# First loads and first lists of each engine put in another order, and the halves of the next batch's turned parts made on GpSimd

## The chip, the cores and the metric

The kernel runs on one core of a Trainium2 chip. The metric is the device time in microseconds of one launch. A core has five engines with a list of instructions each: TensorE (PE; its weight loads are shown apart as PEld), VectorE (DVE), ScalarE (ACT), GpSimd (POOL) and SyncE (SP), which here only issues DMAs. An engine takes its list strictly in order. Engines meet at semaphores that the kernel sets by hand, so an instruction that waits holds up all that stands behind it on its engine.

## The reference

Four batches of 512 tokens (width 512) attend to 1601 context rows (width 128) with 16 heads, and the result is added to the tokens. Then comes a layer of 8 experts of which each token takes two. Cut to what matters here:

```
def attention(hidden_q, kv_c, Wq, w_kc_q, w_kc_kv, W_qr, W_kr, Wo):   # hidden_q = layernorm(x)
    q_hk = (hidden_q @ Wq.T).reshape(B, S, H, K)
    q_big = rope(einsum('bshk,hkq->bshq', q_hk, w_kc_q))      # 384 wide
    kv_r = rope(kv_c)                                         # 1601 x 128
    q_r = einsum('bshq,hqr->bhsr', q_big, W_qr)               # 64 wide
    k_r = einsum('bld,hdr->bhlr', kv_r, W_kr)
    attn = softmax(einsum('bhsr,bhlr->bhsl', q_r, k_r))
    ctx_c = einsum('bhsl,bld->bhsd', attn, kv_r)
    return einsum('bhsd,hkd->bhsk', ctx_c, w_kc_kv).reshape(B, S, H * K) @ Wo.T
x = x + attention(layernorm(x), ctx_512, ...)
x = x + experts(layernorm(x))                                 # router, top 2 of 8, silu, projection, rms norm
```

## The kernel before

Products are kept near fp32 accuracy by splitting each factor into two halves: `hi` is the factor rounded to fp32r, and `lo` is the factor less `hi`. A product is three matmuls, hi x hi, hi x lo and lo x hi. So every operand of TensorE has to be made twice: a copy with rounding (`hi`, mostly on ScalarE) and a subtraction (`low`, on VectorE or GpSimd).

**Heads.** `head(at)` is written out once for each engine and is called 65 times, for the 64 pairs of batch and head and one round that only finishes. A head takes four groups of 128 queries. For each, TensorE makes the scores (`score_bank`), VectorE their maxima, ScalarE the exponentials `e`, TensorE turns them (`turn_bank`), ScalarE and VectorE make the halves `eT_hi` and `eT_lo`, and TensorE multiplies by the values (`ctx_bank`). Between these stand the steps of the next head's queries, all of which go through one PSUM bank, `item_bank`: `chain_a`, `chain_b` in three pieces, each followed by `chain_rope` on VectorE and `rope` on GpSimd, and `chain_c`.

**The next batch's parts.** In batches 0 to 2, the heads 2 to 13 also prepare one part each of the next batch's inputs, 12 parts in all. Eight are turned: four parts of 128 tokens (heads 2 to 5) and four groups of up to 512 rotated context rows (heads 7, 9, 11, 13). Each is in `next_in` in SBUF, TensorE turns it into `item_bank` (`turn_part`, line 715), ScalarE makes the high half of it into `ahead[0]` (`part_hi`), VectorE the low half into `ahead[1]` (`part_low`), and `part_taken` holds TensorE's next use of `item_bank` until then. SyncE stores both halves (`store_part`) near the end of the head. In the heads 6, 8, 10 and 12, here called rotating heads, GpSimd instead rotates up to 512 context rows in place (`rotate_part`, lines 484 to 490), ScalarE makes their high half (`values_hi_part`, ahead of the third group's exponentials) and GpSimd, at the end of its list for the head, their low half (`values_low_part`). The last group of rows has 128 columns in `next_in` and not 512.

**The start.** Before head 0 nothing is there to overlap with. The first batch's tokens are normed and turned in four groups (`first_inputs(0)` to `(3)`), each turned group is halved on ScalarE and VectorE (`inputs_hi`, `inputs_low`, buffers `xnT`), then `chain_a(0)` needs all four, `chain_b(0, m)` follows with the context's four groups turned in between (`first_inputs(4)` to `(7)`, buffers `kvT`), and then the first keys and `chain_c(0)`. VectorE rotates the context in whole (`rope_keys_crossed`, `rope_keys_straight`, `rope_keys_sums`). SyncE issues the first loads in one queue; the second head's loads wait for the first head's buffers (`load_keys(1)` for `wk_lo`, `load_query(1)` for `qa_ready`). The order of each engine's first list is written out by hand behind its functions, and these lists are the first thing that the change touches.

Of the kernel before, what the change touches and what calls it, by code (L numbers as in the profile page):

```python
# [21 lines left out]
P = 128  # L22
# [6 lines left out]
ST = S // P  # L29
# [85 lines left out]
def attention(nc, mem, sem, x, kv, w_first, w_keys, w_fold, fold_o, rope_q, rope_k, x1_dram, x1_stored,  # L115
# [104 lines left out]
    kr_ready, kr_hi, kr_lo = sem("kr_ready"), sem("kr_hi"), sem("kr_lo")  # L220
    first_kr_hi, first_kr_lo = sem("first_kr_hi"), sem("first_kr_lo")
    a_placed, b_placed = sem("a_placed"), sem("b_placed")
# [6 lines left out]
    kv_mult, kv_roped, kv_hi, kv_lo = sem("kv_mult"), sem("kv_roped"), sem("kv_hi"), sem("kv_lo")  # L229
    pro_turned, pro_hi, pro_lo = sem("pro_turned"), sem("pro_hi"), sem("pro_lo")  # L230
    wq_hi, wq_lo, wo_hi, wo_lo = sem("wq_hi"), sem("wq_lo"), sem("wo_hi"), sem("wo_lo")
    wr_hi, wr_lo = sem("wr_hi"), sem("wr_lo")
# [11 lines left out]
    with nc.Block() as block:  # L244

        @block.sync
        def _(sp):
            one = lambda t, h: t[bass.ds(h, 1)].rearrange("a p n -> (a p) n")

            def load_tokens():  # L250
                sp.dma_start(x_next[:], x[0].rearrange("(t p) d -> p t d", p=P)).then_inc(x_in, 16)

            def load_table():
                sp.dma_start(trig_k[:], rope_k).then_inc(rotary_in, 16)
# [55 lines left out]
            def load_query(n):  # L310
                if n > 0:
                    sp.wait_ge(qa_ready, n)
                sp.dma_start(wq_in[:], w_first[n % H][:, 0:D]).then_inc(wq_loaded, 16)

            def load_rotary(n):
                if n > 0:
                    sp.wait_ge(qb_ready, n * 3)
                    sp.wait_ge(wr_lo, n * 2)
                sp.dma_start(wr_in[:], w_first[n % H][:, D:WK]).then_inc(wr_loaded, 16)
# [89 lines left out]

            load_tokens()  # L410
            sp.wait_ge(pad_ready, 1)
            load_values()
            load_table()
            sp.dma_start(cos_q[:], rope_q[0]).then_inc(tables_in, 16)
            sp.dma_start(sin_q[:], rope_q[1]).then_inc(tables_in, 16)
            load_query(0)
            load_rotary(0)
            load_keys(0)
            load_fold(0)
# [14 lines left out]
        def _(pool):  # L434
# [56 lines left out]

            def values_low_part(b, g):
                k, made = len(GROUPS[g]), (b - 1) * 4 + g
                pool.wait_ge(kv_hi, 1 + made + 1)
                low(ahead[1][:, 0:k, :], next_in[:, 0:k, :], ahead[0][:, 0:k, :]).then_inc(kv_lo, 1)

            def head(at):
                n = at.n
                if at.has(1):
                    rotary_low(n + 1)  # L500
                if at.has(-1):
                    pool.wait_ge(wo_hi, n)
                    low(wo[1][:], wo_in[:], wo[0][:]).then_inc(wo_lo, 1)
                rotates = at.part is not None and at.part >= ST and (at.part - ST) % 2 == 0
                if rotates:
                    rotate_part(at.next_batch, (at.part - ST) // 2)
                if at.has(1):
                    rope(n + 1, 0)
                    rope(n + 1, 1)
                if at.has(2):  # L510
                    keys_low(n + 2, at.p)
                if at.has(1):
                    rope_low(n + 1, 0)
                    rope(n + 1, 2)
                    rope_low(n + 1, 1)
                    rope_low(n + 1, 2)
                if at.has(2):
                    first_low(n + 2)
                if rotates:
                    values_low_part(at.next_batch, (at.part - ST) // 2)  # L520

# [11 lines left out]
        def _(pe):  # L533
# [184 lines left out]
            def part_taken(b, g):  # L718
                pe.wait_ge(pro_lo, b * 8 + g + 1)

# [147 lines left out]
        def _(act):  # L868
# [73 lines left out]

            def part_hi(b, g):
                act.wait_ge(pro_turned, b * 8 + (g + 1))
                u = g if g < 4 else 2 * g - 3
                if (b - 1) * PARTS + u > 0:
                    act.wait_ge(part_stored, ((b - 1) * PARTS + u) * 32)
                k = KD if g < 4 else len(GROUPS[g - 4])
                hi(ahead[0][:, 0:k, :].rearrange("p k c -> p (k c)"), item_bank[:, 0:k * P]).then_inc(pro_hi, 1)

            def values_hi_part(b, g):
                k, made = len(GROUPS[g]), (b - 1) * 4 + g
                act.wait_ge(kv_roped, 2 + (made + 1) * 2)
                hi(ahead[0][:, 0:k, :], next_in[:, 0:k, :]).then_inc(kv_hi, 1)

# [12 lines left out]
            def head(at):  # L968
# [52 lines left out]
                if at.turns() is not None:  # L1021
                    part_hi(nb, at.turns())
                if at.last_in:
# [14 lines left out]
                turned(1, 3)  # L1038
                if at.part is not None and at.turns() is None:
                    values_hi_part(nb, (at.part - ST) // 2)  # L1040
                if after:
# [22 lines left out]

            norm_root(0, std, var)
            query_weights_hi(0, True)
            key_weights_hi(0, 0)
            for g in range(4):
                inputs_hi(g)
            act.wait_ge(qa_ready, 1)  # L1070
            hi(qk[0][:], item_bank[:]).then_inc(qa_hi, 1)
            rotary_weights_hi(0, True)
            key_weights_hi(1, 1)
            query_weights_hi(1)
            inputs_hi(4)
            inputs_hi(5)
            inputs_hi(6)
# [15 lines left out]
        def _(dve):  # L1093
# [33 lines left out]
            def first_keys_lo(n, b, two, c, bank):  # L1127
                lo, width, _ = CHUNKS[c]
                for p in (0, 1):
                    own, other = slice(p * R, (p + 1) * R), slice((1 - p) * R, (2 - p) * R)  # L1130
                    if p == 0:
                        dve.wait_ge(first_kr_hi, b * 4 + (c + 1))
                    else:
                        dve.wait_ge(kr_hi, n * 2 + (c + 1))
                    low(kr[two][p][other, lo:lo + width], bank[own, 0:width],
                        kr[two][p][own, lo:lo + width]).then_inc((first_kr_lo, kr_lo)[p], 1)

# [103 lines left out]

            def part_low(b, g):
                dve.wait_ge(pro_hi, b * 8 + (g + 1))
                k = KD if g < 4 else len(GROUPS[g - 4])
                flat = lambda t: t[:, 0:k, :].rearrange("p k c -> p (k c)")
                low(flat(ahead[1]), item_bank[:, 0:k * P], flat(ahead[0])).then_inc(pro_lo, 1)

            def inputs_low(g):
# [13 lines left out]
            def head(at):  # L1262
# [49 lines left out]
                turned(0, 1)  # L1312
                if at.turns() is not None:
                    part_low(nb, at.turns())
                maximum(1, 1)
# [62 lines left out]
            norm_first()  # L1378
            rope_keys_crossed()
            rope_keys_straight()  # L1380
            for g in range(4):
                inputs_low(g)
            rope_keys_sums()
# [690 lines left out]
```

## Time and profile before

| | |
|---|---|
| median of 3 runs | 2411.51 us (2408.7 to 2412.17) |
| the profiled execution's own time | 2408.88 us |
| its span, first to last instruction | 2407.1 us |
| PE busy, share of the span | 95% |
| PEld | 86% |
| DVE | 84% |
| ACT | 70% |
| POOL | 39% |
| span before head 0's first scores | 54.6 us |
| heads 0 to 63 | about 30 to 34 us each |
| after head 63's last scores | about 324 us |

The span and the shares are of the profiled execution, whose own time has 1.8 us beyond the span. A row of the timeline gives start, duration, engine, line, operation, what it writes and reads, and in brackets how long the engine stood idle before it and what released it. Matmuls overlap their neighbours in such rows, so what counts for TensorE is where the next one starts and whether idle time stands in the PEld rows.

### The profile page before, as it was taken

To read this page: it belongs to the slowest core of one execution; us is meant where nothing else is said; L and a number is where in the kernel's file an instruction comes from. 1 tells how busy PE (TensorE), PEld (TensorE's weight loads), DVE (VectorE), ACT (ScalarE), POOL (GpSimd) and SP (SyncE) were. 2 spreads that over 40 slices of the span, in tenths; PEclk is the share of its full clock that TensorE was granted. 3 is DMA by queue.
4 is the path that set the end of the run, shared out by engine and by line. 5 is a ranking of instruction groups with operands and counts; after the bars stand their busy time and mean duration, and the time that the engine had idled before them with its cause. 6 is when DMAs were issued, how large, how long until landed. Compare 5 with 4: busy or idle time off the path is not lost. (4 is left out here: it accounts for less than half of the span.)

```text
span 2407.1 us, 42650 instructions
## 1 busy us (share of the span) xinstructions
PE 2296.3 (95%) x14520; PEld 2065.2 (86%) x14520; DVE 2031.7 (84%) x3986; ACT 1674.1 (70%) x4320; POOL 943.9 (39%) x877
## 2 busy tenths in 40 slices
PE   4999999999999999999999999999999999867978
PEld 3788889888999999999999999999999999765866
DVE  5889889889999898889998889888898888764438
ACT  3777777777777777777777777777777777553436
POOL 1343444443334444443334444344333334133335
PEclk8999999999999999999999999999999999957989
DMA  3223332233333222234233222333122221363455
GB/s 131 66 81 86 93 95 81 75 126 103 101 84 88 77 81 72 64 117 133 69 84 84 80 80 67 112 93 92 52 58 52 58 58 46 119 246 110 162 173 177
DMA packets 138699, 230.10 MB, mean 96 GB/s; under 512 B 18356, under 2 KB 80952, under 8 KB 135672
## 3 DMA queue, kind: packets, MB, share of 16 engines
q1 hardware_dynamic: 132232, 204.57, 28.8%
q0 software_dynamic: 5680, 18.62, 2.6%
q10 hardware_dynamic: 576, 4.19, 0.4%
q8 instruction: 121, 1.98, 0.3%
q14 instruction: 90, 0.74, 0.1%
HBM read 132.94 MB, written 43.52 MB: 73 GB/s over the span
## 5 line engine op out<-in xcount | busy, mean ns | idle before, releaser
L870 ACT ACTIVATE eT_hi<-turn_bank 128x512 fp32r<-128x512 f32 (+1 forms) x1024 | 493.1, 516 | 464.6 <-PE turn_bank L646 457.9
L1269 DVE TENSOR_REDUCE mx<-score_bank 128x1 f32<-128x402 f32 (+1 forms) x1024 | 561.9, 567 | 101.6 <-PE score_bank L631 96.1
L1095 DVE TENSOR_TENSOR eT_lo<-turn_bank,eT_hi 128x512 fp32r<-128x512 f32 (+1 forms) x1024 | 571.1, 584 | 58.6 <-ACT eT_hi L870 50.1
L987 ACT ACTIVATE e<-score_bank,nmax 128x402 f32<-128x402 f32 (+1 forms) x1024 | 593.4, 595 | 8.3 <-DVE nmax L1274 3.5
L646 PE MATMUL turn_bank<-ident,e 128*128 128x128 f32 (+1 forms) x3328 | 482.2, 273 | 2.0 <-DVE eT_lo L1095 1.6
L467 POOL TENSOR_TENSOR straight<-straight,turned_q 128x512 f32<-128x512 f32 x189 | 242.3, 1296 | 488.1 <-DVE turned_q L1105 475.6
L646 PEld LDWEIGHTS turn_bank<-ident,e 128*128 128x128 f32 (+1 forms) x3328 | 399.3, 140 | 33.1 <-DVE wo_in L1148 3.4
L630 PE MATMUL score_bank<-kr,qc_hi 128*128 128x402 f32 (+1 forms) x1024 | 389.3, 380 | 10.9 <-ACT e L987 5.1
L631 PE MATMUL score_bank<-kr,qc_lo 128*128 128x402 f32 (+1 forms) x1024 | 354.1, 346 | 0.0
L445 POOL TENSOR_TENSOR wr_lo<-wr_in,wr_hi 128x384 fp32r<-128x384 f32 x64 | 64.8, 1012 | 469.1 <-ACT wr_hi L870 469.1
L445 POOL TENSOR_TENSOR qr_lo<-straight,qr_hi 128x512 fp32r<-128x512 f32 x191 | 244.3, 1293 | 5.6 <-ACT qr_hi L870 5.5
L630 PEld LDWEIGHTS score_bank<-kr,qc_hi 128*128 128x128 f32 x1024 | 193.5, 189 | 59.0 <-ACT e L987 35.6
L667 PE MATMUL ctx_bank<-eT_hi,kvl_lo 128*128 128x256 f32 (+1 forms) x1664 | 230.5, 288 | 0.0
L667 PE MATMUL ctx_bank<-eT_hi,kvl_hi 128*128 128x256 f32 (+1 forms) x1664 | 227.4, 286 | 1.5 <-DVE eT_lo L1095 1.5
L667 PE MATMUL ctx_bank<-eT_lo,kvl_hi 128*128 128x256 f32 (+1 forms) x1664 | 225.6, 285 | 0.0
L667 PEld LDWEIGHTS ctx_bank<-eT_lo,kvl_hi 128*128 128x128 f32 (+1 forms) x1664 | 211.7, 188 | 11.5
L667 PEld LDWEIGHTS ctx_bank<-eT_hi,kvl_hi 128*128 128x128 f32 (+1 forms) x1664 | 209.6, 188 | 1.7 <-DVE eT_lo L1095 1.7
L987 ACT ACTIVATION_READ_ACCUMULATOR e<-score_bank,nmax 128x1 f32 x1024 | 209.7, 205 | 0.0
L667 PEld LDWEIGHTS ctx_bank<-eT_hi,kvl_lo 128*128 128x128 f32 (+1 forms) x1664 | 207.0, 189 | 0.0
L631 PEld LDWEIGHTS score_bank<-kr,qc_lo 128*128 128x128 f32 x1024 | 194.7, 190 | 11.4 <-issue 3.8
L445 POOL TENSOR_TENSOR wo_lo<-wo_in,wo_hi 128x512 fp32r<-128x512 f32 x64 | 82.8, 1294 | 287.3 <-ACT wo_hi L870 287.3
L1169 DVE SCALAR_TENSOR_TENSOR x<-turn_bank,recip,x 128x512 f32<-128x512 f32 x256 | 180.6, 746 | 11.2 <-PE turn_bank L538 6.8
(245 smaller groups left out, 4231.5 us busy)
## 6 DMA issues: line engine op xcount, KB each, us to landing
kr<-new_keys_hi SPq DMA_DIRECT2D x186, 100.5 KB, 2.2
kr<-new_keys_lo SPq DMA_DIRECT2D x186, 100.5 KB, 2.2
wr_in<-in_w_first SPq DMA_DIRECT2D x64, 288.0 KB, 2.8
wq_in<-in_w_first SPq DMA_DIRECT2D x64, 256.0 KB, 2.6
wo_in<-wo_scratch SPq DMA_DIRECT2D x48, 256.0 KB, 2.6
h_scratch<-h SPq DMA_DIRECT2D x39, 256.0 KB, 2.0
early_ew<-in_expert_w SPq DMA_DIRECT2D x8, 1024.0 KB, 12.5
kr<-new_keys_hi SPq DMA_DIRECT2D x62, 99.0 KB, 2.2
```

Of the source, the lines that this page charges most:

```text
L445: return nc.gpsimd.tensor_tensor(out, full, f32(high), ALU.subtract)
L467: nc.gpsimd.tensor_tensor(straight[:, m, :], straight[:, m, :], turned_q[:, m % 2, :], ALU.add).then_inc(rope_sum, 1)
L630: nc.tensor.matmul(score_bank[:, c, 0:width], q[0], k, start=True, stop=False)
L631: nc.tensor.matmul(score_bank[:, c, 0:width], q[1], k, start=False, stop=True).then_inc(scores_ready, 1)
L646: mm = nc.tensor.transpose(turn_bank[g % 2][0:rows, i, :], e32[:, lt * P:lt * P + rows], ident[:])
L667: mm = nc.tensor.matmul(out, kvl[kp][0:rows, lt, :], eT[half][ep][0:rows, lt, :], start=(part == 0 and lt == 0), stop=(part == 2 and lt == ...
L870: return nc.scalar.activation(out, in_, ACT.Copy)
L987: nc.scalar.activation(e32[:, lo:lo + width], score_bank[:, c, 0:width], ACT.Exp, bias=nmax[:, at.p, t:t + 1], accum_out=sums[:, at.p, t, ...
L1095: return nc.vector.tensor_tensor(out, full, f32(high), ALU.subtract)
L1169: nc.vector.scalar_tensor_tensor(x1[:, j, :], out, recip[:, p, j:j + 1], x1[:, j, :], ALU.mult, ALU.add).then_inc(op_done, 1)
L1269: nc.vector.tensor_reduce(mx[:, c:c + 1], score_bank[:, c, 0:CHUNKS[c][2]], AX.X, ALU.max).then_inc(max_part, 1)
```

## The change

It has two parts.

The first is the start. The load of the first head's query weights (`load_query(0)`) is issued right behind the tokens, and those of the rotary and key weights ahead of the two query tables. ScalarE halves the turned tokens and the context's groups 4 and 5 ahead of weights that it used to halve first, and makes the rotary weights' high half before `qk_hi`. VectorE halves the first two token groups between the two steps of the context's rotation.

The second is the 36 parts of the later batches. ScalarE copies a turned part from `item_bank` back into `next_in` in place of making its high half; this copy frees `item_bank` (`part_out`). GpSimd makes both halves from `next_in`: `part_halves` for the 24 turned ones, and `values_halves` for the 12 rotated ones, both ahead of the head's `rope`. VectorE's `part_low` and ScalarE's `values_hi_part` are gone. A semaphore of the first keys, `first_kr_lo`, which nothing waited for, goes too.

```diff
@@ sync: the first loads
             load_tokens()
+            load_query(0)
             sp.wait_ge(pad_ready, 1)
             load_values()
             load_table()
+            load_rotary(0)
+            load_keys(0)
             sp.dma_start(cos_q[:], rope_q[0]).then_inc(tables_in, 16)
             sp.dma_start(sin_q[:], rope_q[1]).then_inc(tables_in, 16)
-            load_query(0)
-            load_rotary(0)
-            load_keys(0)
@@ gpsimd
-            def values_low_part(b, g):
+            def values_halves(b, g):
                 k, made = len(GROUPS[g]), (b - 1) * 4 + g
+                pool.wait_ge(kv_roped, 2 + (made + 1) * 2)
+                nc.gpsimd.tensor_copy(ahead[0][:, 0:k, :], next_in[:, 0:k, :]).then_inc(kv_hi, 1)
                 pool.wait_ge(kv_hi, 1 + made + 1)
                 low(ahead[1][:, 0:k, :], next_in[:, 0:k, :], ahead[0][:, 0:k, :]).then_inc(kv_lo, 1)
+
+            def part_halves(b, g):
+                pool.wait_ge(part_out, (b - 1) * 8 + g + 1)
+                u = g if g < 4 else 2 * g - 3
+                if (b - 1) * PARTS + u > 0:
+                    pool.wait_ge(part_stored, ((b - 1) * PARTS + u) * 32)
+                k = KD if g < 4 else len(GROUPS[g - 4])
+                nc.gpsimd.tensor_copy(ahead[0][:, 0:k, :], next_in[:, 0:k, :]).then_inc(pro_hi, 1)
+                pool.wait_ge(pro_hi, b * 8 + g + 1)
+                low(ahead[1][:, 0:k, :], next_in[:, 0:k, :], ahead[0][:, 0:k, :]).then_inc(pro_lo, 1)
...
                 if rotates:
                     rotate_part(at.next_batch, (at.part - ST) // 2)
+                    values_halves(at.next_batch, (at.part - ST) // 2)
+                if at.turns() is not None:
+                    part_halves(at.next_batch, at.turns())
...
-                if rotates:
-                    values_low_part(at.next_batch, (at.part - ST) // 2)
@@ tensor
             def part_taken(b, g):
-                pe.wait_ge(pro_lo, b * 8 + g + 1)
+                pe.wait_ge(part_out, (b - 1) * 8 + g + 1)
@@ scalar
-            def part_hi(b, g):
+            def part_back(b, g):
                 act.wait_ge(pro_turned, b * 8 + (g + 1))
-                u = g if g < 4 else 2 * g - 3
-                if (b - 1) * PARTS + u > 0:
-                    act.wait_ge(part_stored, ((b - 1) * PARTS + u) * 32)
                 k = KD if g < 4 else len(GROUPS[g - 4])
-                hi(ahead[0][:, 0:k, :].rearrange("p k c -> p (k c)"), item_bank[:, 0:k * P]).then_inc(pro_hi, 1)
-
-            def values_hi_part(b, g):
-                k, made = len(GROUPS[g]), (b - 1) * 4 + g
-                act.wait_ge(kv_roped, 2 + (made + 1) * 2)
-                hi(ahead[0][:, 0:k, :], next_in[:, 0:k, :]).then_inc(kv_hi, 1)
+                nc.scalar.activation(next_in[:, 0:k, :].rearrange("p k c -> p (k c)"), item_bank[:, 0:k * P], ACT.Copy).then_inc(part_out, 1)
...
-                if at.part is not None and at.turns() is None:
-                    values_hi_part(nb, (at.part - ST) // 2)
...
@@ vector
-            def part_low(b, g):
-                dve.wait_ge(pro_hi, b * 8 + (g + 1))
-                k = KD if g < 4 else len(GROUPS[g - 4])
-                flat = lambda t: t[:, 0:k, :].rearrange("p k c -> p (k c)")
-                low(flat(ahead[1]), item_bank[:, 0:k * P], flat(ahead[0])).then_inc(pro_lo, 1)
...
             rope_keys_crossed()
+            inputs_low(0)
+            inputs_low(1)
             rope_keys_straight()
-            for g in range(4):
-                inputs_low(g)
+            inputs_low(2)
+            inputs_low(3)
             rope_keys_sums()
```

The first list of ScalarE, from its first instruction that is not a table load. `xnT_hi` are the halves of the turned tokens, `kvT_hi` those of the turned context, `wq`, `wr`, `wc` and `wk` the weights. Before:

```order
L941 ACTIVATE std<-var 128x4
L870 ACTIVATE wq_hi<-wq_in 128x512
L870 ACTIVATE wk_hi<-wk_in 128x128
L870 ACTIVATE xnT_hi<-turn_bank 128x4x128 x4
L870 ACTIVATE qk_hi<-item_bank 128x512
L870 ACTIVATE wr_hi<-wr_in 128x384
L870 ACTIVATE wc<-wr_in 128x3x64
L870 ACTIVATE wk_hi<-wk_in 128x128
L870 ACTIVATE wq_hi<-wq_in 128x512
L870 ACTIVATE kvT_hi<-turn_bank 128x512 x3
```

The same stretch of ScalarE's list in the changed kernel:

```order
L955 ACTIVATE std<-var 128x4
L884 ACTIVATE xnT_hi<-turn_bank 128x4x128 x2
L884 ACTIVATE wq_hi<-wq_in 128x512
L884 ACTIVATE xnT_hi<-turn_bank 128x4x128 x2
L884 ACTIVATE wr_hi<-wr_in 128x384
L884 ACTIVATE wc<-wr_in 128x3x64
L884 ACTIVATE wk_hi<-wk_in 128x128
L884 ACTIVATE qk_hi<-item_bank 128x512
L884 ACTIVATE kvT_hi<-turn_bank 128x512 x2
L884 ACTIVATE wk_hi<-wk_in 128x128
L884 ACTIVATE wq_hi<-wq_in 128x512
L884 ACTIVATE kvT_hi<-turn_bank 128x512
```

Two groups of tokens now stand ahead of every weight, and two groups of the context ahead of the second head's `wk_hi` and `wq_hi`.

GpSimd's list in the first rotating head (batch 0, head 6), from the rotation's last step (into `next_in`) to the next head's first instruction; `straight` is the query rope's sum. Before:

```order
L490 TENSOR_TENSOR next_in<-next_in,next_t 128x4x64
L467 TENSOR_TENSOR straight<-straight,turned_q 128x512 x2
L445 TENSOR_TENSOR wk_lo<-wk_in,wk_hi 128x128
L445 TENSOR_TENSOR qr_lo<-straight,qr_hi 128x512
L467 TENSOR_TENSOR straight<-straight,turned_q 128x512
L445 TENSOR_TENSOR qr_lo<-straight,qr_hi 128x512 x2
L445 TENSOR_TENSOR wq_lo<-wq_in,wq_hi 128x512
L445 TENSOR_TENSOR ahead_lo<-next_in,ahead_hi 128x512
L445 TENSOR_TENSOR wr_lo<-wr_in,wr_hi 128x384
```

The same place in the changed kernel:

```order
L491 TENSOR_TENSOR next_in<-next_in,next_t 128x4x64
L496 CAST ahead_hi<-next_in 128x512
L446 TENSOR_TENSOR ahead_lo<-next_in,ahead_hi 128x512
L468 TENSOR_TENSOR straight<-straight,turned_q 128x512 x2
L446 TENSOR_TENSOR wk_lo<-wk_in,wk_hi 128x128
L446 TENSOR_TENSOR qr_lo<-straight,qr_hi 128x512
L468 TENSOR_TENSOR straight<-straight,turned_q 128x512
L446 TENSOR_TENSOR qr_lo<-straight,qr_hi 128x512 x2
L446 TENSOR_TENSOR wq_lo<-wq_in,wq_hi 128x512
L446 TENSOR_TENSOR wr_lo<-wr_in,wr_hi 128x384
```

The copy with rounding (CAST) is new on GpSimd, and the subtraction has moved from behind `wq_lo` to ahead of the query's rope. In the heads that turn a part the same two instructions stand at the same place, ahead of `straight`.

## Rows read from the trace of the kernel before

**Rows 1.** Windows of five heads: us, then busy time (instructions) per engine, clock, DMA.

```profile
249.86:282.50 32.64, 32.64 (x210) 29.06 (x209) 28.84 (x58) 23.95 (x65) 17.31 (x17) 1.00 0.32 90
...
801.25:833.13 31.88, 31.85 (x212) 29.12 (x211) 28.64 (x58) 24.00 (x65) 12.12 (x11) 1.00 0.29 79
833.13:864.73 31.60, 31.60 (x209) 28.76 (x208) 28.30 (x57) 23.84 (x65) 17.28 (x17) 1.00 0.29 81
1467.93:1499.21 31.28, 31.28 (x208) 28.84 (x208) 28.15 (x57) 23.52 (x65) 14.13 (x17) 1.00 0.24 62
1656.64:1687.90 31.26, 31.26 (x209) 28.83 (x208) 28.10 (x57) 23.43 (x64) 12.14 (x11) 1.00 0.21 56
```

**Rows 2.** Timeline of PEld: fourth group's first scores, rotating head and last batch.

```profile
854.87 0.19 PEld L630 LDWEIGHTS score_bank<-kr,qc_hi 128*128 128x128 f32 x1 [0.33 <-ACT e L987]
...
1678.10 0.19 PEld L630 LDWEIGHTS score_bank<-kr,qc_hi 128*128 128x128 f32 x1
```

**Rows 3.** Timeline of ACT in the rotating head at 833.13.

```profile
853.10 0.62 ACT L870 ACTIVATE ahead_hi<-next_in 128x512 fp32r<-128x512 f32 x1
```

**Rows 4.** Timeline of the turning head at 801.25, around its part.

```profile
810.78 0.42 PEld L715 LDWEIGHTS item_bank<-ident,next_in 128*128 128x128 f32 x4 [0.36 <-DVE qk_lo L1095]
...
812.11 0.69 DVE L1095 TENSOR_TENSOR ahead_lo<-item_bank,ahead_hi 128x512 fp32r<-128x512 f32 x1
```

**Rows 5.** Timeline of POOL: the rope in the turning and in the rotating head.

```profile
820.21 2.54 POOL L467 TENSOR_TENSOR straight<-straight,turned_q 128x512 f32<-128x512 f32 x2 [8.45 <-DVE turned_q L1105]
...
851.42 2.55 POOL L467 TENSOR_TENSOR straight<-straight,turned_q 128x512 f32<-128x512 f32 x2 [3.74 <-DVE turned_q L1105]
```

**Rows 6.** Groups by line of POOL: busy us, mean ns of one, then idle before.

```profile
L445 POOL TENSOR_TENSOR wo_lo<-wo_in,wo_hi 128x512 fp32r<-128x512 f32 x64 | 82.8, 1294 | 287.3 <-ACT wo_hi L870 287.3
...
L1574 POOL TENSOR_TENSOR ew_lo<-early_ew,ew_hi 128x2048 fp32r<-128x2048 f32 x6 | 27.2, 4530 | 38.0 <-ACT ew_hi L1724 37.9
...
L435 POOL MEMSET qc_lo<- 64x512 f32 x1 | 0.5, 520 | 0.3 <-POOLq L2067 0.3
```

**Rows 7.** Timeline of SP: the issue of the context's table.

```profile
5.03 0.37 SPq L254 DMA_DIRECT2D trig_k<-in_rope_k  x1
```

**Rows 8.** DMA of 0 to 20 us: GB/s per half us, then KB and us to landing.

```profile
GB/s 0 0 0 0 139 143 258 303 389 397 381 340 228 313 329 280 231 226 364 426 394 431 408 467 393 430 418 414 431 360 404 402 347 324 118 0 0 0 0 0
...
trig_k<-in_rope_k SPq DMA_DIRECT2D x1, 832.0 KB, 6.8
```

**Rows 9.** Timeline of ACT at the start.

```profile
16.24 0.63 ACT L870 ACTIVATE wq_hi<-wq_in 128x512 fp32r<-128x512 f32 x1 [6.40 <-DMA wq_in<-in_w_first]
...
27.11 0.60 ACT L870 ACTIVATE qk_hi<-item_bank 128x512 fp32r<-128x512 f32 x1 [5.73 <-PE item_bank L538]
...
31.99 0.31 ACT L870 ACTIVATE wk_hi<-wk_in 128x128 fp32r<-128x128 f32 x1 [3.62 <-DMA wk_in<-in_w_keys]
...
33.33 0.63 ACT L870 ACTIVATE wq_hi<-wq_in 128x512 fp32r<-128x512 f32 x1 [1.03 <-DMA wq_in<-in_w_first]
```

**Rows 10.** Timeline of DVE at the start.

```profile
11.92 1.02 DVE L1225 TENSOR_TENSOR kv_t<-kv_r,trig_k 128x832 f32<-128x832 f32 x1
...
38.10 0.69 DVE L1102 TENSOR_TENSOR straight<-item_bank,cos_q 128x512 f32<-128x512 f32 x1 [1.14 <-PE item_bank L538]
...
52.63 1.89 DVE L1095 TENSOR_TENSOR kvl_lo<-kv_r,kvl_hi 128x1664 fp32r<-128x1664 f32 x1
```

**Rows 11.** Timeline of PE at the start.

```profile
10.78 1.94 PE L699 MATMUL turn_bank<-ident,x_next 128*128 128x128 f32 x8 [10.78 <-DVE x_next L1185]
...
22.15 0.80 PE L536 MATMUL item_bank<-xnT_hi,wq_hi 128*128 128x512 f32 x1 [1.41 <-DVE xnT_lo L1095]
...
29.24 0.50 PE L536 MATMUL item_bank<-qk_hi,wr_hi 128*128 128x512 f32 x1 [1.73 <-POOL wr_lo L445]
...
36.42 0.80 PE L536 MATMUL item_bank<-qk_hi,wr_hi 128*128 128x512 f32 x1 [5.77 <-DVE turned_q L1105]
...
54.58 0.70 PE L630 MATMUL score_bank<-kr,qc_hi 128*128 128x402 f32 x1 [4.70 <-DVE kvl_lo L1095]
```

More of the change, by code:

```diff
@@ L220, in attention @@
     kr_ready, kr_hi, kr_lo = sem("kr_ready"), sem("kr_hi"), sem("kr_lo")
-    first_kr_hi, first_kr_lo = sem("first_kr_hi"), sem("first_kr_lo")
+    first_kr_hi = sem("first_kr_hi")
     a_placed, b_placed = sem("a_placed"), sem("b_placed")
@@ L230, in attention @@
     pro_turned, pro_hi, pro_lo = sem("pro_turned"), sem("pro_hi"), sem("pro_lo")
+    part_out = sem("part_out")
     wq_hi, wq_lo, wo_hi, wo_lo = sem("wq_hi"), sem("wq_lo"), sem("wo_hi"), sem("wo_lo")
@@ L1021, in head @@
                 if at.turns() is not None:
-                    part_hi(nb, at.turns())
+                    part_back(nb, at.turns())
                 if at.last_in:
@@ L1065, in _ @@
             norm_root(0, std, var)
+            inputs_hi(0)
+            inputs_hi(1)
             query_weights_hi(0, True)
+            inputs_hi(2)
+            inputs_hi(3)
+            rotary_weights_hi(0, True)
             key_weights_hi(0, 0)
-            for g in range(4):
-                inputs_hi(g)
             act.wait_ge(qa_ready, 1)
             hi(qk[0][:], item_bank[:]).then_inc(qa_hi, 1)
-            rotary_weights_hi(0, True)
+            inputs_hi(4)
+            inputs_hi(5)
             key_weights_hi(1, 1)
             query_weights_hi(1)
-            inputs_hi(4)
-            inputs_hi(5)
             inputs_hi(6)
@@ L1134, in first_keys_lo @@
                         dve.wait_ge(kr_hi, n * 2 + (c + 1))
-                    low(kr[two][p][other, lo:lo + width], bank[own, 0:width],
-                        kr[two][p][own, lo:lo + width]).then_inc((first_kr_lo, kr_lo)[p], 1)
+                    made = low(kr[two][p][other, lo:lo + width], bank[own, 0:width], kr[two][p][own, lo:lo + width])
+                made.then_inc(kr_lo, 1)
             def keys_lo(at, i):
@@ L1312, in head @@
                 turned(0, 1)
-                if at.turns() is not None:
-                    part_low(nb, at.turns())
                 maximum(1, 1)
@@ L1379, in _ @@
             rope_keys_crossed()
+            inputs_low(0)
+            inputs_low(1)
             rope_keys_straight()
-            for g in range(4):
-                inputs_low(g)
+            inputs_low(2)
+            inputs_low(3)
             rope_keys_sums()
```

## The prediction

> **What bounds the kernel now.** I read the windows by head first. In the last batch, which prepares nothing, a head takes 31.26 us and TensorE is busy in all of it; a head that turns a part takes 31.88, a rotating head 31.60 [rows 1]. TensorE's clock is 1.00 in all five windows. So in the heads only what puts idle time into TensorE's list counts, and the same head with and without a part tells what the part costs. VectorE is busy for 28.64 of 31.88 us there, but that is a share and not a wait. Then I read TensorE's weight loads, where idle time shows. In the rotating head the fourth group's first score load stands 0.33 us for ScalarE's `e` and starts 21.74 us after the head's start; in the last batch it starts at 21.46 and waits for nothing [rows 1, 2]. What stands ahead of `e` on ScalarE in the one and not in the other is `ahead_hi`, 0.62 us [rows 3]. The turning head has another wait: the transposes stand 0.36 us for `qk_lo` [rows 4]. Last I read the start, where TensorE has nothing to overlap with: head 0's first scores start at 54.58 us [rows 11].
>
> **The start, step by step.** Head 0 begins at the end of one serial path, so each stop on it counts in full.
>
> - Before, ScalarE stood 6.40 us for `wq_in` and began it at 16.24, with the first tokens' halves behind it in its list [rows 9], though two groups of transposes had been done by 12.72 [rows 11]. Now these come first. Their low halves come behind `rope_keys_crossed` on VectorE. That started at 11.92, just as the table had landed (issued 5.03, 6.8 us to landing) [rows 7, 8, 10]. The 256 KB of `wq_in` now go ahead of the table; at the 400 GB/s that the queue reached from 10 us on [rows 8] this is an estimated 0.65 us, so it starts at about 12.5. The bounds are 0 and 2.1 us (256 of 832 KB of the table's 6.8).
> - The two crossed steps then end at 14.45. Two low halves at 0.69 each (`ahead_lo` has their size [rows 4]) end at 15.1 and 15.8, and the rotation's next step of 128x1664, of the size of `kvl_lo`'s 1.89 [rows 10], at 17.7. TensorE turns group 2 from 15.2 and group 3 behind it at 0.97 a group [rows 11], ScalarE's copies take 0.60 [rows 9], and VectorE's third and fourth low halves end at 18.3 and 19.0. `chain_a(0)` starts at 19.05 in place of 22.15: **3.1 us**.
> - `chain_a(0)` lasts from 22.15 to 27.1, so it ends at 24.0. `qk_hi` (0.60) and `qk_lo` (0.69) bring `chain_b(0, 0)` to 25.4. It started at 29.24, held by `wr_lo` [rows 11], which is now made during `chain_a`. The gain is 3.8 us.
> - The large stop came next: TensorE stood 5.77 us before its piece at 36.42 [rows 11]. The rope of the piece before it was behind `inputs_low(4)` on VectorE, that behind `inputs_hi(4)` on ScalarE, and that behind the second head's `wk_hi` (3.62 us of waiting) and `wq_hi` (1.03), done by 34.0 [rows 9]. Now `inputs_hi(4)` follows `qk_hi`. The piece from 25.4 ends at 26.4 to 27.1 (the one at 36.42 was taken up 1.7 us later, at 38.10; its first matmul is 0.80 long and that of 29.24 is 0.50, so 1.0 to 1.7), its two rope products end by 27.8 to 28.4, the next piece ends at 28.9 to 30.1. There VectorE takes it up, which it did at 38.10 [rows 10]: 8.0 to 9.2 us. I take **9.0 us**, since no long idle time of TensorE is left in between.
> - From 38.10 to 54.58 VectorE's list is the same and leads up to `kvl_lo`, on which the first scores wait [rows 10, 11]. I carry it over: head 0 at 45.6. What could be late next is the second head's `wq_hi`, now ahead of `inputs_hi(6)`: it began 6.2 us after `qk_hi` [rows 9]; as late as that it would come at 30.3 where the path wants it at 29.6, so 0.7 us, which the lower end below holds.
>
> **The heads.** Of the 12 rotating heads nine have a full part. Without `ahead_hi` on ScalarE they become as long as the last batch's: 31.60 less 31.26 is 0.34; in the first batch, 32.64 for a full and 32.33 for the short one, 0.31 [rows 1]. Nine times 0.33 is 3.0 us, and the three short ones (31.28 [rows 1]) give 0.02 each. Sum **3.1 us**.
>
> In the 24 turning heads VectorE loses 24 times 0.69 us, 16.6 us of busy time. I count it at nothing. The longer head is explained without it: its 0.36 us of idle time and four transposes, about 0.1 each, are more than the 0.62 that it is longer by. The wait for `qk_lo` stands ahead of `part_low` in VectorE's list and stays. The upper bound is that the relief does reach it, 24 times 0.36, or 8.6 us more. `item_bank` also comes free some 0.7 us sooner, but a wait of TensorE for it would have shown in the 0.62, which is accounted for. ScalarE's copy has the size and place of the old one and costs nothing.
>
> GpSimd gets a CAST and a subtraction in these 24, and in the 12 rotating ones the CAST, with the subtraction moved ahead of the rope. Behind them wait the rope, ScalarE's `qr_hi` and with it the exponentials. In the turning head GpSimd stands idle for 8.45 us before the rope and in the rotating head for 3.74 [rows 5]. A subtraction takes 1.29 [rows 6]. No CAST is in the trace; the rows bound it by a fill of 64x512, 0.52, and a subtraction of 128x512, 1.29 [rows 6]. I take 1.0, between the two. The sum of 2.3 us fits into 3.74, so the cost is nothing. It is nothing up to a CAST of 2.45 us, and ScalarE gives some 0.4 more, as the first sum is done at 852.7 and its place there free at 853.10 [rows 3, 5]. SyncE stores the parts near the head's end and can only be let go earlier.
>
> The row shows 1.29 us for a subtraction on GpSimd against 0.69 on VectorE [rows 4, 6]. The Trainium skill (GPSIMD Engine Reference, Engine selection) says not to put elementwise work with two inputs there, as it is about 2 times slower, and the trace agrees; it calls an operation with one input roughly line rate, which would make the CAST an estimated 0.43 us, 512 elements at 1.2 GHz. With either price the sum stays as it is.
>
> **Sum.** The profiled execution took 2408.88 us. Less 9.0 and 3.1 this is 2396.8. The median shown is 2.6 us above that execution, so I expect the changed kernel's median at 2399 us, 0.5% less.
>
> **Rivals.**
>
> - *The start gives only half.* For: its path has many links, the table may land up to 2.1 us late, and a slower TensorE adds 0.7 a piece. Against: the waits of 6.40, 3.62 and 1.03 are real and go. 5 us in place of 9: 2403. Chance 0.14.
> - *The heads give nothing*, because with `ahead_hi` gone the exponentials wait for a late rope or maximum. Against: the last batch's head shows the place without a wait. 2402. Chance 0.09.
> - *GpSimd's CAST is slow*, and the rope comes late in nine heads. From 2.85 us on each further us costs 9; the kernel is slower than before from a CAST of about 4.2 us. At 5.2, four subtractions' time, this is 21 us: 2420. For: no row shows the operation. Against: 128x2048, four times the columns, are subtracted in 4.53 [rows 6]. Chance 0.05.
> - *GpSimd's reading slows VectorE.* 2.3 us more of it in 24 heads; at half speed VectorE would lose 1.15 and has 0.69 back, so 0.46 times 24 is 11 us, if all reaches TensorE: 2410, no change. Against: VectorE's products there take PSUM as one input. Chance 0.03. The Trainium skill (GPSIMD Engine Reference, Specifications) says that both engines share their SBUF interfaces and contend when VectorE's instruction has two SBUF inputs; no row here shows such a loss.
> - *It doesn't do what it says*, the start's gain being given back in head 0 by loads issued closer together: 2408 to 2411. Chance 0.04.
>
> **How the numbers follow.** The forecast has 0.65. By its own bounds (start 7 to 10 us, heads 2.5 to 7.4, the latter with half of the 8.6 of `qk_lo`'s wait on top of 3.1) it goes from 2394 to 2402. With the first two rivals, and some room for the medians, which differ by 2 to 3 us from run to run, the range is 2392 to 2406. A measurement of this kernel tells about 0.2%, 4.8 us, from no change. Faster by more than that: the forecast and the first two rivals, 0.88. Within: the last two, 0.07. Slower: 0.05.
>
> **What would show it.** Head 0's first scores at 45 to 47 us; `chain_a(0)` at about 19, with no wait of ScalarE for `wq_in` at the start; TensorE's stop of 5.77 us gone. Rotating heads of 31.26 us (32.3 in the first batch), turning heads still at 31.88. A CAST of 0.5 to 1.3 us, and GpSimd idle before the rope in every head. The prediction is wrong if head 0 starts after 48 us, if the rope's row in a rotating head shows no idle time before it, or if the turning heads have changed.

## The result, and the profile after

The changed kernel took 2398.66 us (median, 2397.92 to 2399.22) and the kernel before 2410.36 us in the runs beside it: a ratio of 0.995, with a 95% interval of 0.9936 to 0.9965. That is faster, by 11.7 us; 2399 us were forecast.

The windows of three heads of the changed kernel, in the columns of [rows 1]: one that turns a part, a rotating one, one of the last batch.

```profile
789.67:821.57 31.90, 31.87 (x213) 29.12 (x213) 28.08 (x57) 23.98 (x65) 13.99 (x13) 1.00 0.29 79
821.57:852.84 31.27, 31.27 (x208) 28.85 (x208) 28.13 (x57) 23.41 (x64) 17.89 (x18) 1.00 0.29 81
1643.52:1674.77 31.25, 31.25 (x208) 28.81 (x208) 28.12 (x57) 23.41 (x64) 12.13 (x11) 1.00 0.21 55
```

The rotating head is as long as one that prepares nothing. The turning head has lost 0.56 us of VectorE's busy time and is as long as before. Between the starts of head 0 and head 63 lie 2004.23 us, 3.18 fewer than before.

GpSimd in these two heads (timeline), from the CAST on; these answer to [rows 5].

```profile
800.56 0.61 POOL L506 CAST ahead_hi<-next_in 128x512 fp32r<-128x512 f32 x1 [0.40 <-ACT next_in L961]
...
808.62 2.54 POOL L468 TENSOR_TENSOR straight<-straight,turned_q 128x512 f32<-128x512 f32 x2 [6.09 <-DVE turned_q L1112]
...
836.17 0.61 POOL L496 CAST ahead_hi<-next_in 128x512 fp32r<-128x512 f32 x1
836.86 1.30 POOL L446 TENSOR_TENSOR ahead_lo<-next_in,ahead_hi 128x512 fp32r<-128x512 f32 x1
839.87 2.54 POOL L468 TENSOR_TENSOR straight<-straight,turned_q 128x512 f32<-128x512 f32 x2 [1.71 <-DVE turned_q L1112]
```

A CAST is 0.61 us. GpSimd still stands idle before the rope in both kinds of head, for 6.09 and 1.71 us, so the rope doesn't wait for its new work.

TensorE's weight loads: the transposes of [rows 4] still stand 0.36 us, and the fourth group's score load in the rotating head ([rows 2]) no longer waits. It starts 21.45 us after the head's start, as in the last batch.

```profile
799.21 0.42 PEld L729 LDWEIGHTS item_bank<-ident,next_in 128*128 128x128 f32 x4 [0.36 <-DVE qk_lo L1102]
```

```profile
843.02 0.19 PEld L644 LDWEIGHTS score_bank<-kr,qc_hi 128*128 128x128 f32 x1
```

The start on ScalarE, VectorE and TensorE (timeline of the changed kernel), to be held against [rows 9 to 11].

```profile
12.05 0.60 ACT L884 ACTIVATE xnT_hi<-turn_bank 128x512 fp32r<-128x512 f32 x1 [2.06 <-PE turn_bank L713]
12.28 1.02 DVE L1232 TENSOR_TENSOR kv_t<-kv_r,trig_k 128x832 f32<-128x832 f32 x1
...
13.40 0.62 ACT L884 ACTIVATE wq_hi<-wq_in 128x512 fp32r<-128x512 f32 x1
...
18.49 0.80 PE L550 MATMUL item_bank<-xnT_hi,wq_hi 128*128 128x512 f32 x1 [1.62 <-DVE xnT_lo L1102]
...
24.99 0.47 PE L550 MATMUL item_bank<-qk_hi,wr_hi 128*128 128x512 f32 x1 [1.14 <-DVE qk_lo L1102]
...
27.09 0.62 ACT L884 ACTIVATE wq_hi<-wq_in 128x512 fp32r<-128x512 f32 x1
...
27.31 0.50 PE L550 MATMUL item_bank<-qk_hi,wr_hi 128*128 128x512 f32 x1 [0.94 <-DVE turned_q L1112]
...
28.31 0.69 DVE L1109 TENSOR_TENSOR straight<-item_bank,cos_q 128x512 f32<-128x512 f32 x1 [0.46 <-PE item_bank L552]
...
44.71 0.70 PE L644 MATMUL score_bank<-kr,qc_hi 128*128 128x402 f32 x1 [4.53 <-DVE kvl_lo L1102]
```

`chain_a(0)` starts 3.66 us sooner, `chain_b(0, 0)` 4.25, the piece after it 9.11, VectorE takes that up 9.79 sooner, and head 0 starts 9.87 sooner. In this stretch none of ScalarE's copies of weights waits for a load. So the two profiled executions differ by 13.1 us up to head 63, and yet only by 10.6 in their spans (2407.1 and 2396.5). The rest is behind the heads, told in the section on why.

### The profile page after: what moved, and what is told of

The parts are those of the page before. It is cut to its first block and busy times, and to the rows that moved or that the text cites. A ratio compares the mean times of both kernels' runs of the same rounds, so it can differ in the third digit from the quotient of the medians.

```text
span 2396.5 us, 42674 instructions
## 1 busy us (share of the span) xinstructions
PE 2289.6 (96%) x14520; PEld 2062.4 (86%) x14520; DVE 2016.6 (84%) x3962; ACT 1668.3 (70%) x4308; POOL 992.8 (41%) x937
```

## The experiments

All were timed beside the kernel before, 9 to 27 runs of it each time, whose median was 2409.3 to 2410.5 us. "Heads" are from the profile of each.

**The start alone.** The diff of the loads and of the first lists, on the kernel before.

> The kernel before with only the change at the start (loads and lists); the parts of the later batches as before. My theory, by place: head 0's first scores at 44.7 us as in the changed kernel (54.58 before), rotating heads still 31.6 us, turning heads 31.9, so 9.9 us less than before: ratio 0.996. Rival, the start's gain is partly given back in the first heads by loads that are issued closer together: head 0 at 44.7 but its length over 30.5 us, gain under 8. Rival, the parts matter for the start too (they don't run there): head 0 later than 45.5.

Measured 2399.92 us against 2409.82, ratio 0.996 (0.9946 to 0.9973). Head 0 starts at 45.88 and is 29.88 long; the turning and rotating heads are 31.93 and 31.56. The gain is there and is not given back. The start itself came 1.2 us later than in the changed kernel, past the 45.5 that I had named as the sign that the parts matter for it. They don't: the two experiments at the end have the same start with the old parts and begin head 0 at 44.79 and 44.81. Half of the 1.2 us is in `chain_a(0)`, which took 5.52 us up to `qk_hi` here and 4.97 in the changed kernel. Its matmuls are 0.63 us long until the granted clock rises from 0.50 to 1.00 and 0.40 behind that, and here it rose only behind the last of them.

**The parts alone.** The diff of the 36 parts, on the kernel before.

> The kernel before with only the change of the 36 parts; the start as before. My theory: head 0 at 54.6, the nine full rotating heads 0.33 us shorter (31.26 in batches 1 and 2), turning heads unchanged at 31.9: 3.1 us less in all, ratio 0.9987, which 5 rounds can hardly tell from nothing, so the heads' lengths in the profile decide. Rival, VectorE's relief of 0.69 us in 24 heads counts: turning heads 31.55 or less, 8 us or more in all.

2407.48 us against 2409.82, ratio 0.999 (0.9981 to 0.9999). The windows of a turning and a rotating head:

```profile
801.38:833.27 31.89, 31.86 (x213) 29.10 (x212) 28.06 (x57) 24.01 (x65) 14.01 (x13) 1.00 0.29 79
833.27:864.51 31.24, 31.24 (x209) 28.82 (x209) 28.11 (x57) 23.43 (x64) 17.95 (x18) 1.00 0.30 81
```

The heads are as expected. Its head 0 started at 55.77, 1.2 us later than in the profile before with the same code there: this start varies by that much from run to run.

**The loads alone.**

```diff
+            load_query(0)
             sp.wait_ge(pad_ready, 1)
...
+            load_rotary(0)
+            load_keys(0)
             sp.dma_start(cos_q[:], rope_q[0]).then_inc(tables_in, 16)
```

> The kernel before with only the order of the first loads changed. My theory: ScalarE makes wq_hi at about 10 us but then stands for the key weights until about 13.5, VectorE's rotation comes before the low halves as before, so chain_a(0) starts 1.8 us sooner (20.3) and head 0 at 52.7: 1.8 us less. Rival, the 6.40 us that ScalarE stood for wq_in were the start's limit: chain_a(0) 3.5 us or more sooner, 4 to 6 us less in all.

2409.0 us against 2409.82, ratio 0.9998 (0.9989 to 1.0007): no difference that can be told. ScalarE in its trace:

```profile
9.72 0.61 ACT L870 ACTIVATE wq_hi<-wq_in 128x512 fp32r<-128x512 f32 x1
13.03 0.31 ACT L870 ACTIVATE wk_hi<-wk_in 128x128 fp32r<-128x128 f32 x1 [2.69 <-DMA wk_in<-in_w_keys]
...
18.54 0.60 ACT L870 ACTIVATE xnT_hi<-turn_bank 128x512 fp32r<-128x512 f32 x1 [4.23 <-PE turn_bank L699]
```

The wait of 6.40 us for `wq_in` is gone and the next ones, for the key weights and for VectorE's place in its own list, took over. `chain_a(0)` started at 20.77 and head 0 at 53.85, where I had 20.3 and 52.7. The interval, from 2.7 us less to 1.7 more, doesn't exclude my 1.8 us less. It excludes the rival's 4 to 6.

Part of what the loads might give was lost in a new place. VectorE's four norms of the tokens took 2.86 us, and 1.91 in the kernel before. GpSimd's `wq_lo`, which now comes 6.5 us sooner, runs beside them:

```profile
10.07 2.86 DVE L1185 TENSOR_SCALAR x_next<-x_next,mv,rstd 128x512 f32<-128x512 f32 x4
10.42 1.32 POOL L445 TENSOR_TENSOR wq_lo<-wq_in,wq_hi 128x512 fp32r<-128x512 f32 x1 [7.72 <-ACT wq_hi L870]
```

In the changed kernel `wq_hi` stands behind two token groups, so `wq_lo` comes at 14.11, when the norms are done.

**The lists alone.** ScalarE's and VectorE's first lists as in the changed kernel, the loads as before.

> The kernel before with only ScalarE's and VectorE's first lists changed; the loads in the order of before, so wq_in lands at 16.2 us. My theory: groups 0 and 1 are halved at 12 us, groups 2 and 3 stand behind wq_hi at 16.2 to 16.9 on ScalarE, chain_a(0) starts at 18.9 and head 0 at 45.1: 9.5 us less, nearly all of the start's gain. Rival, the loads' order carries it: 6 us less or under.

2400.1 us against 2409.82, ratio 0.9962 (0.9948 to 0.9975); `chain_a(0)` at 18.69, head 0 at 44.91. ScalarE waits 3.03 us for the load here and nothing comes of it:

```profile
16.20 0.63 ACT L870 ACTIVATE wq_hi<-wq_in 128x512 fp32r<-128x512 f32 x1 [3.03 <-DMA wq_in<-in_w_first]
16.73 1.07 ACT L870 ACTIVATE xnT_hi<-turn_bank 128x512 fp32r<-128x512 f32 x2
```

The lists make the start's gain, and the order of the loads adds nothing on top of them that these runs can tell.

**Two groups first.** One move in ScalarE's list on the kernel before.

```diff
             rotary_weights_hi(0, True)
+            inputs_hi(4)
+            inputs_hi(5)
             key_weights_hi(1, 1)
             query_weights_hi(1)
-            inputs_hi(4)
-            inputs_hi(5)
             inputs_hi(6)
```

> The kernel before with one move alone: on ScalarE the context's groups 4 and 5 are halved ahead of the second head's key and query weights. My theory: TensorE's stop of 5.77 us before chain_b(0, 1) goes, VectorE takes that piece up at 32.7 in place of 38.10, head 0 at 49.2: 5.4 us less. Rival, the second head's weights, now later on ScalarE, take the stop's place (they land at 33.3 as before and the context's group 6 is behind them): 3 us less or under.

2406.04 us against 2409.27, ratio 0.9986 (0.9977 to 0.9995), so 3.2 us less, near the rival's bound. The move did what it should: VectorE took the piece up at 33.76, where this kernel's siblings with the old list have 38.10 to 38.87.

```profile
31.16 0.60 ACT L870 ACTIVATE kvT_hi<-turn_bank 128x512 fp32r<-128x512 f32 x1 [1.82 <-PE turn_bank L704]
32.39 0.31 ACT L870 ACTIVATE wk_hi<-wk_in 128x128 fp32r<-128x128 f32 x1 [0.63 <-DMA wk_in<-in_w_keys]
33.76 0.63 ACT L870 ACTIVATE wq_hi<-wq_in 128x512 fp32r<-128x512 f32 x1 [1.06 <-DMA wq_in<-in_w_first]
34.61 0.60 ACT L870 ACTIVATE kvT_hi<-turn_bank 128x512 fp32r<-128x512 f32 x1 [0.21 <-PE turn_bank L704]
```

Group 6 then waits for TensorE's transposes and not for the weights, so the rival's mechanism is not seen. Head 0 started at 51.03, 3.5 to 4.7 us before those siblings' 54.58 to 55.77; I expected it at 49.2. Two pieces of the missing 1.8 us are in the trace. `chain_a(0)` again took 5.52 us in place of 4.96, 0.6 more by the clock. And the late weights cost something in another way than the rival's: GpSimd's `wq_lo` now runs beside VectorE's rope sums, which took 1.81 us in place of 1.29. The rest, 0.7 us, is open.

```profile
34.47 1.27 POOL L445 TENSOR_TENSOR wq_lo<-wq_in,wq_hi 128x512 fp32r<-128x512 f32 x1 [1.24 <-ACT wq_hi L870]
35.08 1.81 DVE L1374 TENSOR_TENSOR straight<-straight,turned_q 128x512 f32<-128x512 f32 x2
```

**The rotated parts alone.** On the kernel before.

```diff
                     rotate_part(at.next_batch, (at.part - ST) // 2)
+                    values_halves(at.next_batch, (at.part - ST) // 2)
...
-                    values_low_part(at.next_batch, (at.part - ST) // 2)
...
-                    values_hi_part(nb, (at.part - ST) // 2)
```

> The kernel before with only the 12 rotated parts changed: ScalarE's high half goes to GpSimd and GpSimd's low half ahead of the rope. My theory: this alone gives what the parts give, rotating heads 31.26 us in batches 1 and 2, 3.1 us less. Rival, the relief of ScalarE needs that of VectorE in the turning heads: nothing, or under 1 us.

2406.6 us against 2409.27, ratio 0.9987 (0.9978 to 0.9996). Rotating heads 31.28, turning ones 31.91: this is the whole gain of the parts.

**The turned parts alone.** `part_back`, `part_halves` and the hold on `part_out`, on the kernel before; ScalarE's copy waits for one semaphore more.

> The kernel before with only the 24 turned parts changed (ScalarE copies back, GpSimd makes both halves, VectorE's low half gone); for the four groups of context rows ScalarE's copy also waits for the rotated part's low half, which is long done. My theory: turning heads stay at 31.9 us, since their two costs, the wait for qk_lo and the transposes, stay: no change within 1 us. Rival, VectorE's 16.6 us of relief count: turning heads 31.55 or less, 8 us less.

2409.34 us against 2409.27, ratio 1.0001 (0.9992 to 1.001).

```profile
801.75:833.67 31.92, 31.89 (x212) 29.13 (x211) 28.07 (x57) 24.02 (x65) 14.02 (x13) 1.00 0.29 79
```

VectorE is busy for 28.07 us in place of 28.64, and the head is as long as before. The relief is worth nothing where it stands.

**Turned later.** The changed kernel with one move on TensorE.

```diff
-                if part is not None:
-                    turn_part(n, nb, part)
                 if before:
                     context(n - 1, 1, 0, n == 1)
+                if part is not None:
+                    turn_part(n, nb, part)
                 score(1, 2)
```

> The changed kernel with one move on TensorE: a part is turned behind the 13 context matmuls that used to follow it, so the wait for qk_lo has passed by then. My theory of the turning heads (0.36 us of waiting and 0.42 of transposes make them 0.65 longer) says that they shrink to 31.7 us or less, 0.2 to 0.36 us in each of 24: 5 to 8 us less than the changed kernel, about 2392 us. Rival, item_bank then comes free too late for chain_b and the wait only moves there: no change against the changed kernel.

2391.61 us (2390.24 to 2391.8) against 2409.27, ratio 0.9921 (0.9908 to 0.9935), and 7 us less than the changed kernel, 5.6 of them between the starts of head 0 and head 63. A turning head:

```profile
786.64:818.35 31.71, 31.71 (x212) 29.27 (x211) 28.07 (x57) 23.99 (x65) 14.02 (x13) 1.00 0.30 80
```

The wait for `qk_lo` is gone from TensorE's loads. What is left over the plain head, 0.45 us, is the transposes (0.42). This is the fastest version.

**Three more CASTs, and six more.** In the changed kernel, in rotating heads only.

```diff
                 pool.wait_ge(kv_roped, 2 + (made + 1) * 2)
+                for again in range(3):                        # 6 in the other
+                    nc.gpsimd.tensor_copy(ahead[0][:, 0:k, :], next_in[:, 0:k, :]).then_inc(cast_again, 1)
+                    pool.wait_ge(cast_again, made * 3 + again + 1)
                 nc.gpsimd.tensor_copy(ahead[0][:, 0:k, :], next_in[:, 0:k, :]).then_inc(kv_hi, 1)
```

> The changed kernel with the CAST of each rotated part done four times, three more than needed, each waiting for the one before: 0.69 us each, 2.07 us more on GpSimd ahead of the rope in a rotating head. In the changed kernel GpSimd stands idle for 1.71 us there. My theory: the rope comes 0.36 us late, which ScalarE's own slack of about 0.4 takes up: rotating heads within 0.1 us of 31.26, no change. Rival, the rope has no slack, or GpSimd's busy time slows VectorE: rotating heads 0.4 us or more longer, 3 us or more.

2396.6 us (2395.48 to 2396.78), rotating heads 31.25: no cost. The median is 2 us less than the changed kernel's, which nothing in the heads explains; the stretch behind the heads is 324.4 us long in this profile and 326.8 in the changed kernel's (see the end of the next section).

> The changed kernel with the CAST of each rotated part done seven times: 4.14 us more ahead of the rope where 1.71 are free. My theory: the rope comes 2.4 us late, 0.4 are taken up, the exponentials of the third group and the fourth group's scores come 2.0 us late: nine rotating heads of 33.3 us, 18 us more than the changed kernel (2417). Rival, TensorE has other work that fills the gap: under 9 us more.

2414.32 us against 2409.5, ratio 1.0019 (1.001 to 1.0029), 15.7 us more than the changed kernel.

```profile
829.54:862.62 33.08, 31.72 (x209) 28.77 (x208) 28.29 (x57) 23.51 (x64) 21.42 (x24) 1.00 0.28 77
```

The rotating head is 1.81 us longer with 4.14 us more on GpSimd. If each us past the room costs one, GpSimd has 2.3 us to spare there, its idle 1.71 and 0.6 behind it; I had put that at 0.4. These two runs show that the room is at least 2.07 us, and no run between them shows where exactly it ends.

**Turned later, with the old parts.** The start as changed, the parts on ScalarE and VectorE, and the move of *turned later*.

> The start as in the changed kernel, the 36 parts as in the kernel before (ScalarE the high half, VectorE the low half, which frees item_bank), and TensorE turns a part behind the 13 context matmuls as in the experiment before. Asks whether VectorE's relief is worth something once the wait for qk_lo is gone. My theory: no, turning heads are 31.7 us here too (rotating 31.6), about 2394.5 us, 3 more than with the new parts. Rival, with the part turned 1.8 us later the hold of item_bank until VectorE's low half reaches chain_b, and the move of the halves to GpSimd is what made room: turning heads 31.9 us or more, 2399 us.

2409.06 us against 2410.45, ratio 0.9996 (0.9987 to 1.0006): nearly all of the start's gain is lost, 9.1 us against the start alone. The rival's sign (31.9 us or more) is met, and the loss is greater than it said. VectorE and ScalarE in a turning head:

```profile
807.49 0.69 DVE L1097 TENSOR_TENSOR ahead_lo<-item_bank,ahead_hi 128x512 fp32r<-128x512 f32 x1 [1.28 <-ACT ahead_hi L870]
```

```profile
809.85 0.60 ACT L987 ACTIVATE e<-score_bank,nmax 128x402 f32<-128x402 f32 x1 [1.07 <-DVE nmax L1276]
```

```profile
808.23 0.19 PEld L536 LDWEIGHTS item_bank<-qk_hi,wr_hi 128*128 128x128 f32 x1 [0.38 <-DVE ahead_lo L1097]
```

VectorE stands 1.28 us for the part's high half, with the second group's maxima behind it, and these hold ScalarE's exponentials. TensorE waits for the low half as well. The head is 32.42 us.

**And the low half later too.**

```diff
-                if at.turns() is not None:
-                    part_low(nb, at.turns())
                 maximum(1, 1)
                 maximum(1, 2)
                 maximum(1, 3)
                 shift(1)
+                if at.turns() is not None:
+                    part_low(nb, at.turns())
```

> As the experiment before (start changed, parts on ScalarE and VectorE, part turned behind the context matmuls), and VectorE's low half of the part stands behind the second group's maxima in its list, no longer ahead of them. My theory of the 32.4 us turning heads: VectorE stood about 1.3 us for the part's high half with the maxima behind it. With the low half behind them nothing waits: turning heads 31.7 us, 2394.5 us, so the place in VectorE's list was the cost and not VectorE's busy time. Rival, item_bank's hold is the limit, or the 0.69 us of VectorE count here: turning heads 32.0 us or more, over 2400 us.

2423.62 us against 2410.46, ratio 1.0057 (1.0044 to 1.0071). My theory fell, the rival holds. The heads are 32.98 us, and the waits of TensorE's weight loads over the whole run (total us, times, longest) are:

```profile
PEld score_bank L630 <- ACT e L987: 35.7, 111, 1.8
PEld item_bank L536 <- DVE ahead_lo L1097: 29.0, 24, 1.3
```

Now TensorE stands about 1.2 us in each of the 24 heads for the low half, which holds `item_bank`. So neither place of the two in VectorE's list allows the later turning, and the copy back with both halves on GpSimd does. That is what the turned parts' edit is worth: nothing alone, and with the turning moved 31.71 against 32.42 us. This holds for the 21 heads with a full part, 15.0 us in all; the three whose part has 128 columns are as long with the old parts as with the new. The medians differ by 17.45 us; the rotated parts, which differ in this pair too, make 2.8 of the rest.

## Why the prediction was right, step by step

- **The rotating heads** were right in place and size. [Rows 1] gave 3.1 us; the 12 heads gave 3.09 (3.18 between the starts of head 0 and head 63), and the rotated parts alone give it. The prediction's 32.33 us for the short part in the first batch is not among [rows 1]; it is this window of the kernel before:

```profile
446.85:479.18 32.33, 32.33 (x211) 29.19 (x210) 28.74 (x58) 23.64 (x65) 14.13 (x17) 1.00 0.26 70
```

- **The turning heads** were right too: that VectorE's relief counts for nothing was shown by the turned parts alone. The relief was 15.3 us and not 16.6, since in three of the 24 heads the part has 128 columns and `part_low` took 0.28 us there. The bound of 8.6 us for `qk_lo`'s wait was not reached: the wait stayed, at 0.36 to 0.39 in all 24.
- **The start** was right in its links, with 9.87 us for my 9.0. The table landed 0.4 us later than before (7.2 us behind its issue for 6.8) and not 0.65. VectorE stood 0.12 us for it, for a start at 12.28 and not 12.5; its last norm kept it until 12.16. Before, that norm had ended at 12.00, behind the table's landing at 11.83, so there the table had held nothing. VectorE's two rotation steps and low halves then ran a bit closer together (18.49 for 19.05). The pieces of `chain_b` ended at the early end of my 1.0 to 1.7, and VectorE took up the second of them 9.79 us sooner, outside my 8.0 to 9.2: that term was too small, by what these two came early. The bound that I kept for the second head's `wq_hi` was not needed: it came at 27.09.
- **What I read too much into** was `wq_in`. I counted the 6.40 us that ScalarE stood for it as a stop of the path and its load's place as part of the cure. The loads alone gave nothing measurable (and slowed VectorE's norms), and without them the lists gave 9.7 of 9.9 us. The stop was ScalarE's list, in which the tokens' halves stood behind a load that they did not need.
- **GpSimd's room** was 2.3 us where I said 2.85 less a CAST of 1.0, about 1.85; the CAST took 0.61, within its bounds of 0.52 and 1.29. The slow CAST is ruled out by its row, and the missing gain in the heads by the windows of the rotating heads.
- **GpSimd slowing VectorE** doesn't happen in the heads: the turning head's length is the same to 0.02 us, and VectorE's 12 full `eT_lo` in one of them take 0.686 us each in both kernels. It does happen at the start (below).
- **The end** was a term that the sum did not have. From the last scores to the end of the span there were 324.3 us before and 326.8 after. The work is the same. In the windows below, at the same distance from the last scores (107.5 us), TensorE is at the same expert products. Its granted clock is the third figure from the end: before, then after.

```profile
2190.40:2192.90 2.50, 2.50 (x14) 2.05 (x14) 0.00 (x0) 0.40 (x1) 0.00 (x0) 1.00 0.17 66
```

```profile
2177.30:2179.80 2.50, 2.50 (x7) 1.92 (x7) 0.00 (x0) 0.00 (x0) 0.00 (x0) 0.50 0.16 66
```

At 1.00 (2.4 GHz) 14 matmuls fit where 7 do at 0.50 (1.2 GHz). In the one execution the clock rose 107.5 us behind the last scores, in the other 2.6 us later. Over all 14 profiles this end is 323.9 to 326.8 us long, with the old parts (324.2 to 326.2) as with the new (323.9 to 326.8). The four longest, from 325.9 on, are the four with the lowest mean granted clock in it, 0.830 or 0.831 against 0.834 to 0.844 in the others. So I take it for where the clock's steps fall and not for a cost of the change; it was not tested by itself. The start varies too, by 1.2 to 1.3 us for the same lists and loads, of which up to 0.7 is `chain_a(0)` and its clock, and head 0 is 29.2 to 30.5 us long. The 11.7 us between the medians lie between 10.6 and 13.1. That they come within 0.4 us of the 12.1 that were forecast, and the median within 0.4 of 2399, is in part luck: the start gave 0.9 more than the sum had in the profiled pair, and the end took 2.5 back.

## What to carry to other kernels

Where the engine that bounds the kernel is full, hold the same stretch with and without the extra work against each other: that gave the 3.1 us to a tenth, and told that 15.3 us of relief on an engine at 90% would give nothing. Relief that gives nothing where it stands can still free a buffer sooner, and then the order around it is to be tried anew: one move on TensorE was worth 6 to 7 us after the change and cost 9 without its parts. At a start, ask of each list what stands behind a load without needing it, before the loads' order is touched; and ask what an engine that gets its work sooner will then run beside.

## What the runs showed of the hardware

A CAST from fp32 to fp32r on GpSimd takes 0.61 us for 128x512 (and 0.69 to the next instruction, with a semaphore between), half of the subtraction's 1.29. At 128 columns it takes 0.29, so each further element of a partition adds 0.84 ns, and 0.18 us are there at any length, if two sizes tell. The Trainium skill (GPSIMD Engine Reference, Engine selection) has operations with one input at roughly line rate. The trace agrees for what an element adds; the prediction's estimate from it, 0.43 us, lacks the fixed 0.18.

GpSimd and VectorE held each other up where both worked in SBUF alone and VectorE had two inputs there. The rows show one of VectorE's two sums in the kernel before (alone), then the same sum and two subtractions of GpSimd in the changed one; the other sum took 1.02 and 1.42 us:

```profile
22.01 1.02 DVE L1234 TENSOR_TENSOR kv_r<-kv_r,kv_t 128x832 f32<-128x832 f32 x1
```

```profile
18.35 1.51 DVE L1241 TENSOR_TENSOR kv_r<-kv_r,kv_t 128x832 f32<-128x832 f32 x1
...
18.94 1.38 POOL L446 TENSOR_TENSOR wc<-wr_in,wc 128x192 fp32r<-128x192 f32 x1
...
20.28 1.23 POOL L446 TENSOR_TENSOR wk_lo<-wk_in,wk_hi 128x128 fp32r<-128x128 f32 x1
```

In the kernel before the same subtractions take 0.59 and 0.46 us. The one just ahead of them, `wr_lo`, was under way when the sum began and kept its 1.00 us. The rows read as if each instruction waited for the one that had begun before it: 18.94 and 1.38 is 20.32, which is 0.46 behind the end of VectorE's sum (19.86). It is the same in *two groups first*, where `wq_lo` kept its 1.27 us and one sum of 0.69 took 1.21. In *the loads alone* one of the four norms, whose other inputs are single columns, took 1.49 us in place of 0.54. So this one case had it without two whole inputs in SBUF. The Trainium skill (GPSIMD Engine Reference, Specifications) names this contention. The prediction said that no row shows it, which was so of the rows before. In the heads, where VectorE's products take one input from PSUM, no such loss was seen.
